# Grouped attention of a fused network: values evicted with bias by VectorE, ScalarE reordered, a finer-grained compression stage

**Profile.** One profiled execution on the slowest core, in us unless ns is written; L12 is line 12 of the kernel. 1 busy time (PEld: TensorE's weight loads), 2 busy tenths in 40 slices (PEclk: granted clock), 3 DMA queues, 4 the chain that ended last, 5 costly groups with the idle time before them and its releaser, 6 DMA issues. The chain is left out here.

```text
span 2323.5 us, 50507 instructions
## 1 busy us (share of the span) xinstructions
PE 2075.4 (89%) x21628; PEld 1424.3 (61%) x21628; DVE 1414.9 (61%) x2246; ACT 1141.2 (49%) x2052; POOL 449.8 (19%) x345
## 2 busy tenths in 40 slices
PE   6758759999589999876779999999999999999997
PEld 1122327788433333543658787787778787787785
DVE  6869754444445555265556666676666666666664
ACT  0046022332245555203536666666666666666664
POOL 0000131111000000012333213222232222223121
PEclk9979879999789999877989999999999999999998
DMA  9900032221230000001200010100101010010000
GB/s 391 390 9 0 22 106 73 59 68 29 100 69 0 0 0 0 17 10 45 116 1 1 23 37 23 37 1 22 38 23 37 23 38 1 23 37 1 1 1 10
DMA packets 24694, 109.35 MB, mean 47 GB/s; under 512 B 2724, under 2 KB 11972, under 8 KB 16832
## 3 DMA queue, kind: packets, MB, share of 16 engines
q1 hardware_dynamic: 24520, 106.78, 12.7%
HBM read 89.41 MB, written 0.56 MB: 39 GB/s over the span
## 5 line engine op out<-in xcount | busy, mean ns | idle before, releaser
L2645 PE MATMUL gh_psH<-gh_w,gh_zT 128*128 128x256 f32 x2048 | 496.8, 386 | 0.6 <-DVE g_hacc L2617 0.6
L2645 PEld LDWEIGHTS gh_psH<-gh_w,gh_zT 128*128 128x128 f32 x2048 | 369.6, 190 | 80.8 <-issue 40.7
L2500 POOL TENSOR_TENSOR gh_p<-gh_p,gh_tot 128x800 f32<-128x800 f32 x128 | 192.3, 1523 | 812.6 <-DVE gh_tot L2605 812.6
L2716 PEld LDWEIGHTS gh_psR<-g_xT,gh_qkv 128*128 128x128 f32 x2016 | 236.6, 193 | 24.4 <-issue 21.3
L2716 PE MATMUL gh_psR<-g_xT,gh_qkv 128*128 128x128 f32 x2016 | 248.8, 282 | 2.8 <-ACT gh_qT L2564 2.8
L2537 ACT ACTIVATE gh_sq<-gh_zT 128x2048 f32<-128x2048 f32 x64 | 236.1, 3689 | 1.5 <-DVE gh_dred L2579 1.5
L2603 DVE TENSOR_REDUCE gh_tot<-gh_p 128x16 f32<-128x1600 f32 x64 | 116.5, 1820 | 123.8 <-ACT gh_p L2555 123.8
L2568 ACT ACTIVATE gh_pT<-gh_psR 100x512 f32<-100x512 f32 x256 | 139.3, 594 | 89.0 <-PE gh_psR L2654 88.9
L2564 ACT ACTIVATE gh_qT<-gh_psR 128x512 f32<-128x512 f32 x252 | 150.3, 597 | 61.8 <-PE gh_psR L2716 61.8
L2597 DVE TENSOR_REDUCE gh_top<-gh_psS 128x16 f32<-128x1600 f32 x64 | 116.8, 1824 | 93.0 <-PE gh_psS L2681 93.0
L2579 DVE TENSOR_REDUCE gh_dred<-gh_sq 128x128 f32<-128x2048 f32 x64 | 145.7, 2276 | 1.5 <-ACT gh_sq L2537 1.3
(11 more groups left out here) (497 smaller groups left out, 3484.2 us busy)
## 6 DMA issues: line engine op xcount, KB each, us to landing
gene_ring<-in_genes SPq DMA_DIRECT2D x39, 1120.0 KB, 11.9
gh_w<-in_g_w SPq DMA_DIRECT2D x8, 2048.0 KB
delta_y_rolled<-delta_y SPq DMA_DIRECT2D x32, 448.0 KB
gh_qkv<-in_g_qkv SPq DMA_DIRECT2D x8, 1224.5 KB, 5.3
lstm_w<-in_lstm SPq DMA_DIRECT2D x1, 4608.0 KB, 14.8
lstm_maskB<-lstm_mask_rows SPq DMA_DIRECT2D x4, 1024.0 KB, 13.5
delta_w<-in_delta SPq DMA_DIRECT2D x1, 1408.0 KB, 7.2
g_pre<-in_g_pre SPq DMA_DIRECT2D x1, 1405.0 KB
```

The source lines that it names most:

```text
L2500: nc.gpsimd.tensor_tensor(PR[:, spans, :, :], PR[:, spans, :, :], tot[:, spans, :].unsqueeze(3).broadcast_to([P, SPANS // 2, 4, LATENT]), ...
L2645: ins = mm(psH[:, 0:FF2], zT[:, t.v % 2, h, :, :].rearrange("p r t -> p (r t)"), W1[:, t.out_group % 2, h, :], start=h == 0, stop=h == GHE ...
L2716: ins = mm(to[:, h * P:(h + 1) * P], G[:, group % 2, lo:lo + GDIM], XT[:, tile * P:(tile + 1) * P], start=True, stop=True)
```

**Timings so far.**

| | before |
|---|---|
| median of three executions | 2324.49 us (2323.53 to 2326.98) |
| profiled execution, its own time | 2325.33 us |
| its span in the trace | 2323.5 us |
| mean granted TensorE clock | 0.949 |
| busy over the span: TensorE / VectorE / ScalarE / GpSimd | 2075.4 / 1414.9 / 1141.2 / 449.8 us |
| `compress`, from the first to the last of its instructions | 1134.4 to 1176.8 us |
| `heads`, the same | 1177.1 to 2301.7 us |

**Reference program.**

```python
xn = _l2norm(x, d) * gamma_norm
q = (xn @ Wq_w + Wq_b).reshape(b, s, G, H, DQK)
kv = xn @ Wkv_w + Wkv_b
k, v = (kv[..., :G * DQK], kv[..., G * DQK:])
w = jax.nn.silu(k @ aw1_w + aw1_b) @ aw2_w + aw2_b
w1 = jax.nn.softmax(w, axis=-1) / s
w2 = jax.nn.softmax(w, axis=-2) / L * LSW
w = (w1 + w2) / (1.0 + LSW)
kc = jnp.einsum('bsd,bsl->bld', k, w).reshape(b, L, G, DQK)
vc = jnp.einsum('bsd,bsl->bld', v, w).reshape(b, L, G, DV)
qk = jnp.einsum('bsghd,blgd->bghsl', q, kc) * (1.0 / DQK ** 0.5)
att = jax.nn.softmax(qk, axis=-1)
z = jnp.einsum('bghsl,blgd->bsghd', att, vc).reshape(b, s, G * H * DV)
zn = _l2norm(z, G * H * DV) * wz_g1
h1 = jax.nn.silu(zn @ wz_w1 + wz_b1)
```

**Change tried.**

- Values are projected outside the counted rounds of `psR` and evicted by VectorE with one multiply-add for each bank and parity, bias included, in slot 0 for group 0 and in the `preps` slots for the rest. ScalarE's scaled copies and GpSimd's addition go, from `compress` too.
- In a `preps` slot ScalarE evicts the keys ahead of the square. From slot 2 on it alternates the copies of z and of the queries; in slots 0 and 1 the queries come before the exponential, and TensorE asks for them earlier as well.
- In the last slots TensorE's output work is split differently, six heads of unit 62 moving ahead of the last transposes.
- `compress`: the gate goes in two halves, `aw2_b` enters through a matmul of one row, two scalings are folded into others, an exponential on one column comes early, the first queries come before the transposes of `wl`, ScalarE writes both halves of `wS` and the odd half of `wT`, and the fills of `KT`, `hacc` and `dacc` wait for the normalised tokens.

```diff
...
             norm.power(pool)
+            pool.wait_ge(s["x"], TILES)
             nc.gpsimd.memset(KT[:, :, :, :, :], 0.0).then_inc(s["kzero"], 1)
-            pool.wait_ge(s_g[0], 16)
-            nc.gpsimd.tensor_tensor(bvp[:, :, :], g0("bv").unsqueeze(1).broadcast_to([P, 2, GDIM]),
-                                    w("parity").unsqueeze(2).broadcast_to([P, 2, GDIM]), ALU.mult
-                                    ).then_inc(s["bvp"], 1)
-            pool.wait_ge(s["bvp"], 1)
-            pool.wait_ge(s["read"], 4)
-            nc.gpsimd.tensor_tensor(V[:, 0, :, :, :], V[:, 0, :, :, :],
-                                    bvp[:, :, :].unsqueeze(1).broadcast_to([P, TILES, 2, GDIM]), ALU.add)
+            nc.gpsimd.memset(hacc[:, :, :], 0.0)
+            nc.gpsimd.memset(dacc[:, :, :], 0.0)
 
...
-            act.wait_ge(s["a1ps"], 1)
-            a(A1[:, :], psW[0:LATENT, :], ACT.Silu, bias=m[:, :]).then_inc(s["a1"], 1)
+            for q in range(2):
+                act.wait_ge(s["a1ps"], q + 1)
+                a(A1[:, q * HALF:(q + 1) * HALF], psW[0:LATENT, q * HALF:(q + 1) * HALF], ACT.Silu, bias=m[:, :]
+                  ).then_inc(s["a1"], 1)
+            a(early[:, :], w("gamma"), ACT.Exp)
             act.wait_ge(s["wps"], 1)
...
             a(kbq_b[:, :], psM[:, 1, P:2 * P], ACT.Copy).then_inc(s["kbq"], 1)
             a(kbq[:, :], psM[:, 0, P:2 * P], ACT.Copy).then_inc(s["kbq"], 1)
+            act.wait_ge(s["sub"], 1)
+            a(tk[:, :, :], tk[:, :, :], ACT.Exp).then_inc(s["exp"], 1)
             act.wait_ge(s["kzero"], 1)
             first_keys(0)
-            act.wait_ge(s["sub"], 1)
-            a(tk[:, :, :], tk[:, :, :], ACT.Exp).then_inc(s["exp"], 1)
-            first_keys(1)
             act.wait_ge(s["sublat"], 1)
             a(wl[:, :, :], wl[:, :, :], ACT.Exp).then_inc(s["explat"], 1)
-            first_values(0)
-            first_values(1)
-            first_queries(0)
-            first_queries(1)
-            act.wait_ge(s["copied"], 1)
-            a(wS[:, :, 1, :], wcopy[:, :, :], ACT.Identity, scale=w("parity_scaled")[:, 1:2])
-            first_queries(2)
-            first_queries(3)
+            first_keys(1)
+            for r in range(ROUNDS):
+                first_queries(r)
+            act.wait_ge(s["wl"], 1)
+            act.wait_ge(s["zero"], 1)
+            a(odd(wT, 1), odd(wl, None), ACT.Copy)
+            act.wait_ge(s["wlps"], 1)
+            for par in range(2):
+                a(wS[:, :, par, :], psX[:, :, :, 0:LATENT].rearrange("p a i l -> p (a i) l"), ACT.Identity,
+                  scale=w("parity_scaled")[:, par:par + 1])
...
+            logits = psX[:, :, :, 0:LATENT].rearrange("p a i l -> p (a i) l")
             dve.wait_ge(s["wps"], 1)
-            o.after(v.tensor_tensor(tk[:, :, :], psX[:, :, :, 0:LATENT].rearrange("p a i l -> p (a i) l"),
-                                    w("aw2_row").unsqueeze(1).broadcast_to([P, TILES, LATENT]), ALU.add))
-            o.after(v.tensor_reduce(top[:, :], tk[:, :, :], AX, ALU.max))
-            v.tensor_tensor(tk[:, :, :], tk[:, :, :], top[:, :].unsqueeze(2).broadcast_to([P, TILES, LATENT]),
+            o.after(v.tensor_reduce(top[:, :], logits, AX, ALU.max))
+            v.tensor_tensor(tk[:, :, :], logits, top[:, :].unsqueeze(2).broadcast_to([P, TILES, LATENT]),
...
-            o.after(v.tensor_scalar_mul(tot[:, :], tot[:, :], 0.5 / PLACES))
-            v.tensor_tensor(tk[:, :, :], tk[:, :, :], tot[:, :].unsqueeze(2).broadcast_to([P, TILES, LATENT]),
-                            ALU.mult).then_inc(s["p1"], 1)
+            v.scalar_tensor_tensor(tk[:, :, :], tk[:, :, :], 0.5 / PLACES,
+                                   tot[:, :].unsqueeze(2).broadcast_to([P, TILES, LATENT]), ALU.mult, ALU.mult
+                                   ).then_inc(s["p1"], 1)
             dve.wait_ge(s["explat"], 1)
...
-            o.after(v.tensor_scalar_mul(totf[:, :], totf[:, :], 0.5 / LATENT))
-            o.after(v.tensor_tensor(wl[:, :, :], wl[:, :, :],
-                                    totf[:, :].unsqueeze(2).broadcast_to([LATENT, ROWS, PLACES]), ALU.mult))
+            o.after(v.scalar_tensor_tensor(wl[:, :, :], wl[:, :, :], 0.5 / LATENT,
+                                           totf[:, :].unsqueeze(2).broadcast_to([LATENT, ROWS, PLACES]),
+                                           ALU.mult, ALU.mult))
...
-            for par in range(2):
-                rows = wl[:, :, :].rearrange("p (n r) t -> p n r t", r=2)[:, :, par, :]
-                v.tensor_copy(wT[:, par, :, :].rearrange("p (n r) t -> p n r t", r=2)[:, :, par, :], rows)
-            dve.wait_ge(s["wlps"], 1)
-            v.tensor_copy(wcopy[:, :, :], psX[:, :, :, 0:LATENT].rearrange("p a i l -> p (a i) l")
-                          ).then_inc(s["copied"], 1)
-            dve.wait_ge(s["copied"], 1)
-            v.tensor_scalar_mul(wS[:, :, 0, :], wcopy[:, :, :], w("parity_scaled")[:, 0:1])
+            even = wl[:, :, :].rearrange("p (n r) t -> p n r t", r=2)[:, :, 0, :]
+            v.tensor_copy(wT[:, 0, :, :].rearrange("p (n r) t -> p n r t", r=2)[:, :, 0, :], even)
...
+            row_one = w("one", 1).broadcast_to([1, P])
+            for half in range(2):
+                mm(psX[:, half, :, 0:LATENT], row_one,
+                   w("aw2_row", 1).unsqueeze(1).broadcast_to([1, TILES // 2, LATENT]), start=True, stop=False)
             pe.wait_ge(s["m"], 1)
             for q in range(2):
                 pe.wait_ge(s["xT"], q + 1)
-                ins = mm(psW[0:LATENT, q * HALF:(q + 1) * HALF], M[:, :], XT[:, q * HALF:(q + 1) * HALF],
-                         start=True, stop=True)
-            ins.then_inc(s["a1ps"], 1)
+                mm(psW[0:LATENT, q * HALF:(q + 1) * HALF], M[:, :], XT[:, q * HALF:(q + 1) * HALF],
+                   start=True, stop=True).then_inc(s["a1ps"], 1)
...
-            pe.wait_ge(s["a1"], 1)
             for q in range(2):
+                pe.wait_ge(s["a1"], q + 1)
                 mm(psT[0:LATENT, q * HALF:(q + 1) * HALF], w("aw2", LATENT), A1[:, q * HALF:(q + 1) * HALF],
                    start=True, stop=True)
-            for i in range(TILES):
-                ins = mm(psX[:, i // 4, i % 4, 0:LATENT], A1[:, i * P:(i + 1) * P], w("aw2", LATENT),
-                         start=True, stop=True)
+                for i in range(q * TILES // 2, (q + 1) * TILES // 2):
+                    ins = mm(psX[:, q, i % 4, 0:LATENT], A1[:, i * P:(i + 1) * P], w("aw2", LATENT),
+                             start=False, stop=i % 4 == 3)
             ins.then_inc(s["wps"], 1)
...
-            for r in range(4):
+            for r in range(2):
                 round_(r, projected)
...
             ins.then_inc(s["bqkps"], 1)
+            for r in range(2, 2 + ROUNDS):
+                round_(r, queries)
             pe.wait_ge(s["wl"], 1)
...
-            for r in range(4, 4 + ROUNDS):
-                round_(r, queries)
...
-                self.ask_at = base + PREP * self.preps
+                self.fills = self.preps or v == 0
+                self.filled = 0 if v == 0 else self.group + 1
+                self.ask_at = base + 2 * self.preps
                 self.turn_at = self.ask_at + ROUNDS * self.asks
                 self.end = self.turn_at + SPANS * self.opens
-                self.pieces = (3, 0, 13, 0) if v == UNITS else (GHEADS, 0, 0, 0) if v > UNITS else (2, 10, 2, 2)
+                self.pieces = (6, 0, 10, 0) if v == UNITS else (GHEADS, 0, 0, 0) if v > UNITS else (2, 10, 4, 0) \
+                    if v == UNITS - 1 else (2, 10, 2, 2)
...
-            nc.gpsimd.memset(hacc[:, :, :], 0.0).then_inc(s["gzero"], 1)
-            nc.gpsimd.memset(dacc[:, :, :], 0.0).then_inc(s["gzero"], 1)
...
-                if t.preps:
-                    nc.gpsimd.tensor_tensor(bvp[:, :, :], g(nxt, "bv").unsqueeze(1).broadcast_to([P, 2, GDIM]),
-                                            w("parity").unsqueeze(2).broadcast_to([P, 2, GDIM]), ALU.mult
-                                            ).then_inc(s["bvp"], 1)
-                    pool.wait_ge(s["bvp"], nxt)
-                    pool.wait_ge(s["read"], t.prep_at + PREP)
-                    nc.gpsimd.tensor_tensor(V[:, nxt % 2, :, :, :], V[:, nxt % 2, :, :, :],
-                                            bvp[:, :, :].unsqueeze(1).broadcast_to([P, TILES, 2, GDIM]), ALU.add
-                                            ).then_inc(s["vb"], 1)
...
-                if t.closes:
-                    act.wait_ge(s["zact"], t.v - 1)
-                    act.wait_ge(s["zdve"], t.v - 1)
-                    if t.v > 2:
-                        act.wait_ge(s["dred"], t.v - 2)
-                    a(SQ[:, :, :].rearrange("p n h -> p h n"),
-                      zT[:, t.v % 2, :, :, :].rearrange("p h r t -> p h (r t)"), ACT.Square).then_inc(s["sq"], 1)
                 if t.preps:
                     nxt = t.group + 1
                     for q in range(2):
```

(139 more changed lines are left out.)

**Outcome.** New time over old: 1.0021, so close to no change.

The changed kernel takes 2330.92 us in the median (2327.64 to 2332.39), the kernel before 2325.30 (2323.53 to 2327.27) beside it: a ratio of 1.0021, with a 95% interval of 1.0012 to 1.0029. A gain of 11 us was forecast; the kernel is 5.6 us, 0.2%, slower.

The account below looks back on a forecast made before the run. TensorE was taken as the bound in the 62 middle slots, so only ramp, preparing slots and tail could move the end: 9.5 + 8 - 5.5 - 1 = 11 us gained, so 2313.5 us, range 2308 to 2319.5.

Parts of the forecast that it names:

- four terms: Whole kernel: preparing slots gain about 9.5 us, compression gains 8, slot 0 loses 5.5, tail loses about 1.
- a term put at nothing: The 62 middle slots: TensorE is the bound and hardly waits, so moving evictions between other engines gains nothing.
- two losses that were taken too small: Slot 0, estimated at 5.5 us lost, and the tail, about 1 us lost.
- Nothing in the middle slots: 62 middle slots: moving evictions between the other engines gains nothing, since TensorE is the bound and hardly waits.
- The order in slot 0: Slot 0: values after VectorE's subtraction, queries after values, exponential only after four query rounds; 5.5 us lost.
- VectorE's previous sum: Tail: the six moved heads wait for this sum, which sits behind VectorE's squares; about 1 us lost.
- the early exponential and the two halves: Compression: exponential taken early and gate split in two halves; together about 1.5 us gained.
- The fill's move: Compression: the fill of the keys no longer sits on the first normalised tile; some 1.5 us gained.
- The forecast's own slow case: VectorE evictions cost far more: slot 0 loses 15 us, preparing slots' probabilities come 2 us later; about 2330 us; slower: 0.04.

**Why the prediction was wrong.**

The forecast was 11 us faster, from four terms: 9.5 gained in the seven slots that prepare a group, 8 gained in the compression, 5.5 lost in slot 0, 1 lost in the tail, and nothing in slot 1 and in the 62 middle slots. The signs of the four terms were right. Measured in the two traces, the kernel is 5.3 us slower, 16.3 us from the forecast: 4.4 of them in the 53 ordinary slots, 4.0 in slots 0 to 2, 3.0 in the tail, 2.4 in the compression, 0.8 in the preparing slots, and 1.6 in the last stage, which the change doesn't touch. So the largest single miss is a term put at nothing; behind it come two losses that were taken too small.

**The main cause.** The changed kernel is 0.2% slower (2330.92 against 2325.30 us) because three of its reorderings put TensorE behind another engine: in slot 0 the exponential behind the queries, in every ordinary slot a query eviction behind a copy of z, and at the end six heads ahead of VectorE's sum. With these three put back and all else kept, the kernel took 2315.41 us, a ratio of 0.9954 (0.9938 to 0.9971) to the kernel before; in the trace 17.0 us went from slot 0 on, 16.5 of them in the stages of these three. That what remains is a gain near the 11 us of the forecast is chance: the forecast reached 11 with 17.5 us of gains and 6.5 of losses.

**"Nothing in the middle slots": the step that failed.** The argument was that TensorE is the bound there and hardly waits, so that moving evictions gains nothing. It did not ask whether ScalarE's new order could lose. The queries share two banks, so TensorE's fourth round of query matmuls waits for the second eviction. Behind both copies of z that eviction ended 2.69 us after the first query matmul; alternating with them it ends at 2.77, since it now follows the second copy without a gap. The slot grew from 16.712 to 16.796 us, 53 times, and the 7 preparing slots by 0.09. With the copies together again, nothing else altered, the slots were back at 16.712 and 5.1 us went. No view of waits names this one, since it lies inside the busy time of the matmuls. The start of the fourth round's first weight load shows it: 0.05 us behind the end of the eviction with either order, in all of the 60 slots. So ScalarE was already pacing this round before the change, with no slack left.

**Slot 0 lost 7.6 us, not 5.5, and slots 1 and 2 another 1.9, not nothing.** The order in slot 0 was forecast rightly: values, then queries, then the exponential. Its price was not. The product of bias and parity, which the forecast doesn't name, takes 1.56 us in slot 0, beside GpSimd's scaling of the output weights, and 0.41 in the preparing slots, where GpSimd rests. And TensorE ran at half its clock behind its waits. After 4.74 us of waiting for the values its 32 query matmuls took 5.38 us (granted clock 0.50 from 1182 to 1184 us), against 3.90 in an ordinary slot before the change. After 5.86 us of waiting for the probabilities it transposed them at a granted clock of 0.50: 16 transposes in 3.79 us, where before the change all of the 16 took 2.6. With only the exponential moved ahead of the query evictions in slot 0, that slot fell to 17.27 us and the first three to 52.0 from 59.3; before the change they took 49.8. So this order was worth 7.3 us. Of the 2.2 us that are left, 0.6 lie in slot 0 and 1.6 in slots 1 and 2. In slot 1 the queries were moved ahead of the exponential too; there TensorE waits 4.69 us for GpSimd, which it didn't before the change, and then transposes at a clock of 0.50. What that order costs by itself stays open, since it was not undone.

**The tail lost 4.0 us, not 1.** That the six heads would wait for VectorE's previous sum was forecast, and the wait came (4.08 us). The forecast has no term for the clock behind it: the 12 matmuls took 5.46 us at a granted clock of 0.50. With the sum ahead of the squares in that one slot the wait was 1.56 us, the same matmuls took 2.83 at 1.00, and the tail was 1.2 us shorter than before the change. The 1.6 us that the last stage took longer are its own clock: its 32 output matmuls took 5.87 us at a mean granted clock of 0.62, and 4.44 at 0.84 before the change. Over all traces this stage took between 21.50 and 23.14 us, with both kinds of tail in either half of that range, so these 1.6 us are not counted to the change.

**The compression gained 5.6 us, not 8.** The scaling that took 4.44 us beside GpSimd's addition and the 0.99 us bias addition went, and TensorE, with the first queries ahead, held the last transposes back by 2.0 us, as forecast. Not counted was the price of the bias in its new form: matmuls of one row and 400 columns, 3.03 us at a granted clock of 0.50, between the transposes and the gate. The gate's operands were ready 3.2 us before its matmuls began. So the early exponential and the two halves, put at 1.5 us gained, don't show: from the first transpose to VectorE's first reduction it took 14.0 us, and 11.3 before, with the bias addition in it. The fill's move let the transposes of the tokens start 1.2 us sooner; 1.5 were counted. TensorE had been idle for 3.46 us just ahead of the transposes. That the one-row matmuls would cost nothing there wasn't tried.

**The preparing slots gained 8.7 us; 9.5 was forecast.** The wait for the keys was the cause, as said: in the kernel before, with the keys put ahead of the square and nothing else changed, these slots fell from 21.88 to 20.87 us and the kernel took 2319.30 us, 0.9969 (0.9957 to 0.9980). The rest of the gain, 0.3 us a slot, is the relief of ScalarE by VectorE; the alternation took 0.6 us back over the seven.

**The forecast's own slow case gave the right time by luck.** It put 2330 us on VectorE's evictions costing far more than taken, with 15 us lost in slot 0 and 2 us in every preparing slot, and the time came out at 2330.92. But the four evictions took 2.73 us, about the 2.6 that were counted, slot 0 lost half of the 15, and the preparing slots gained. A slower kernel had been given a chance of 0.04.

**What to carry to other kernels.**

Where one engine is the bound and hardly waits, a new order on another engine has little to gain and can lose: before moving an instruction on it, read from one period when each buffer comes free and when the bound engine wants it. Here 0.08 us later cost 5 us over 60 periods. A wait of some microseconds on TensorE can cost more than itself, since the matmuls behind it may run at half the clock: give that a term of its own. And try the one reordering that removes the measured wait alone first; here it alone took 0.9969 of the time before, and the whole change 1.0021.

**What the runs showed of the hardware.**

The granted clock falls behind idle time of TensorE. In the tail it was 1.00 ahead of the 4.08 us wait, 0.50 (1.2 of 2.4 GHz) for the 12 matmuls behind it, and 1.00 again right after them; behind a wait of 1.56 us it stayed at 1.00. The price isn't the same each time. In another run the same 12 matmuls, behind a wait of 4.07 us, took 4.51 us at a mean of 0.62. In the kernel before, behind a wait of 2.46 us, the clock fell to 0.50 too, and 4 output matmuls took 1.91 us that take 1.03 in an ordinary slot. The Trainium skill, page "TensorE: Matmul & The Clock Gate", section "Part 1: The HAM clock gate", says that an idle array drops to 1.2 GHz and a busy one returns to 2.4; the trace agrees with both levels.

Some VectorE instructions last until a GpSimd instruction beside them has ended. A scaling of 64 columns took 4.44 us while GpSimd added the bias to the values (4.50 us); a reciprocal on the same columns just ahead of it took 0.55. The product of bias and parity took 1.56 us beside GpSimd's scaling and 0.41 alone. The sum of the squares (128 columns) took 4.57 us beside the same addition in slot 7 before the change, and 0.29 alone; with the keys evicted first in the kernel before, it began 0.4 us ahead of that addition and took 0.43. The Trainium skill, page "SBUF — State Buffer", section "Who interferes with whom", puts this down to a port pair that the two engines lock for whole instructions: `tensor_scalar` in a 2-port mode, or `tensor_tensor` with both inputs in SBUF against a GpSimd instruction that reads. These three agree.

A filling by GpSimd seems to do the same: before the change VectorE's first normalised tile took 1.59 us and came out at 1142.48, as the filling of `KT` (1.80 us) ended at 1142.41, and the eight tiles took 3.48 us. With the filling behind them the first tile took 0.35 us and the eight took 2.14.
